# First layer's h spread by TensorE, w1 loaded in one piece per part, and tile 1's layer 1 between the minis' layers 2

**Profile.** How to read it: one execution, slowest core, us unless ns; L and a number is a source line. 1 busy time by engine, 2 the same in 40 slices (tenths; PEclk the granted TensorE clock), 3 DMA queues, 4 the chain that set the end, 5 groups by cost and what they waited for, 6 DMA issues and landing times.

```text
span 1381.6 us, 19101 instructions
## 1 busy us (share of the span) xinstructions
PE 1357.2 (98%) x6476; PEld 498.2 (36%) x6476; DVE 1187.2 (86%) x410; ACT 585.1 (42%) x1478; POOL 1191.4 (86%) x433
## 2 busy tenths in 40 slices
PE   5979999999999999999999999999999999999999
PEld 3623333333333333333333333333333333333333
DVE  5869888888888889888888888888888888888885
ACT  3434344444344344444343444444443434444422
POOL 5969889898888988898988888988989888989884
PEclk9999999999999999999999999999999999999999
DMA  7736645656545556455565455564555564555630
GB/s 230 268 84 176 183 143 141 169 141 175 163 140 158 153 145 190 144 141 163 142 169 174 131 158 159 152 174 152 140 157 151 159 181 136 146 166 145 175 69 1
DMA packets 49864, 212.14 MB, mean 154 GB/s; under 512 B 6326, under 2 KB 7606, under 8 KB 45622
## 3 DMA queue, kind: packets, MB, share of 16 engines
q1 hardware_dynamic: 44274, 203.51, 51.2%
q10 hardware_dynamic: 5572, 8.40, 2.3%
HBM read 203.49 MB, written 8.39 MB: 153 GB/s over the span
## 4 chain that ended last, share of the span: by engine, by line
PE 96%; DMA 2%; DVE 1%; ACT 1%; issue 0%; SPq 0%; ACTq 0%; DVEq 0%
PE acc_b L677 60%; PE acc_a L677 32%; PE acc_a L683 3%; DMA hrep<-h_scratch 1%; DMA hrep<-h_first_scratch 1%; DVE z L500 0%; DMA hrep<-w1t 0%; ACT h L398 0%; DVE z L517 0%; DMA h_scratch<-h 0%; DMA h_first_scratch<-h 0%; ACT operand L333 0%; DVE z L508 0%; ACT operand L346 0%; SPq L242 0%
## 5 line engine op out<-in xcount | busy, mean ns | idle before, releaser
L500 DVE TENSOR_TENSOR z<-hrep,operand 128x3072 f32<-128x3072 f32 x248 | 763.1, 3087 | 121.5 <-PE acc_b L677 59.8
L677 PE MATMUL acc_b<-z,w2s 128*64 128x512 f32 x3840 | 832.4, 594 | 5.5 <-DVE z L500 5.5
L597 POOL TENSOR_TENSOR z<-hrep,xs 128x1024 f32<-128x1024 f32 x248 | 720.2, 2928 | 96.4 <-PE acc_b L677 82.2
L333 ACT COPY operand<-xs 128x1024 f32<-128x1024 f32 x368 | 371.3, 1015 | 556.4 <-DVE z L500 307.1
L677 PEld LDWEIGHTS acc_b<-z,w2s 128*64 128x64 f32 x3840 | 295.7, 137 | 536.9 <-issue 514.1
L677 PE MATMUL acc_a<-z,w1s 128*64 128x512 f32 x1920 | 417.8, 592 | 1.6 <-DVE z L500 1.6
L500 DVE TENSOR_TENSOR z<-xs,operand 128x3072 f32<-128x3072 f32 x120 | 370.4, 3088 | 44.4 <-ACT operand L333 36.5
L597 POOL TENSOR_TENSOR z<-xs 128x1024 f32<-128x1024 f32 x120 | 349.2, 2933 | 60.3 <-PE acc_b L677 60.3
L677 PEld LDWEIGHTS acc_a<-z,w1s 128*64 128x64 f32 x1920 | 147.0, 137 | 267.0 <-issue 261.2
L364 ACT ACTIVATE h<-h 128x64 f32<-128x64 f32 x256 | 61.7, 242 | 38.5 <-issue 38.5
L398 ACT ACTIVATE h<-acc_b,bias_s 128x64 f32<-128x64 f32 x240 | 71.7, 324 | 13.5 <-PE acc_b L677 12.8
(11 more groups left out here) (45 smaller groups left out, 151.2 us busy)
## 6 DMA issues: line engine op xcount, KB each, us to landing
xs<-xp SPq DMA_DIRECT2D x248, 512.0 KB, 3.3
hrep<-h_scratch SPq DMA_DIRECT2D x31, 2048.0 KB, 13.2
h_scratch<-h ACTq DMA_DIRECT2D x62, 128.0 KB, 2.7
xs<-xp SPq DMA_DIRECT2D x16, 256.0 KB, 5.6
hrep<-h_first_scratch SPq DMA_DIRECT2D x2, 1024.0 KB, 7.9
w2s<-w SPq DMA_DIRECT2D x1, 768.0 KB, 9.6
w1s<-w SPq DMA_DIRECT2D x3, 128.0 KB, 4.3
hrep<-w1t SPq DMA_DIRECT2D x3, 128.0 KB, 5.2
```

The source lines that it names most:

```text
L333: act.copy(operand[at(s, i)[1]][:, :], xs[:, x_parity, slot, :]).then_inc(operand_ready, 1)
L500: dve.tensor_tensor(z[:, place, 0:many, :], vectors(s, i, parity, 0, many), operand[buffer][:, :].unsqueeze(1).broadcast_to((P, many, W)), ...
L597: pool.tensor_tensor(z[:, place, lo:BLK, :], vectors(s, i, parity, lo, BLK), xs[:, x_parity, slot, :].unsqueeze(1).broadcast_to((P, BLK - ...
L677: mm = pe.matmul(acc[h * FEAT:(h + 1) * FEAT, :], weights, values[:, h * T:(h + 1) * T], start=first, stop=last)
```

**Timings so far.**

| | before |
|---|---|
| median time, us | 1381.04 |
| time of the profiled execution, us | 1383.36 |
| its span, us | 1381.6 |
| PE busy, us | 1357.2 (98%) |
| DVE busy, us | 1187.2 (86%) |
| POOL busy, us | 1191.4 (86%) |
| ACT busy, us | 585.1 (42%) |
| HBM read, MB | 203.49 |

**Reference program.**

```python
x0 = x[:, :, None, :]
h = x
xs = []
for W, b in ((W1, b1), (W2, b2)):
    z = (x0 * h[:, None, :, :]).reshape(b_, f0 * f0, d)
    h = relu(einsum('oc,bcd->bod', W, z) + b[None, :, None])
    xs.append(h)
pooled = sum(concatenate(xs, axis=1), axis=2)
return pooled @ Wfc.T + bfc
```

**Change tried.** PE multiplies h of mini 0 by a selection matrix (`sel`, 0 and 1) and so puts each row on its partitions, in two PSUM tiles that serve as operands otherwise; DVE and ACT copy them into `hrep`. h of mini 1 still goes through DRAM. w1 and w1t are stacked and come in one load per part, which now stands before slot 0 of x. Layer 1 of tile 1 is done between layer 2 of mini 0 and layer 2 of mini 1. The latter takes its slots in the order of `LAST_SLOTS`; the load of tile 1's h is issued after slot 3 of tile 2. acc_a and acc_b swap their roles in the steady state.

```diff
 M = W // MINIS
 Q = T // MINIS
-LAYER2 = MINIS * ONE
-TILE1 = LAYER2 + MINIS * TWO
-PROLOGUE = TILE1 + ONE
+FIRST2 = MINIS * ONE
+TILE1 = FIRST2 + TWO
+SECOND2 = TILE1 + ONE
+PROLOGUE = SECOND2 + TWO
+LAST_SLOTS = (4, 0, 1, 2, 3, 5, 6, 7)
...
-        w1t_s = hrep[:, 1].rearrange("p c t -> p (c t)")[:, 0:(C1 + 1) * FEAT].rearrange(
-            "p (c o) -> p c o", o=FEAT)
+        w1_both = hrep[:, 1].rearrange("p c t -> p (c t)")[:, 0:(C1 + 1) * 2 * FEAT].rearrange(
+            "p (c k o) -> p c k o", k=2, o=FEAT)
         operand = [ctx.enter_context(nc.psum_tensor(f"operand{b}", [P, W], F32))
...
-            return n % RING, n % OPERANDS
+            return n % RING, operand_of(n)
+        def operand_of(n):
+            return (n if n < FIRST2 else n + 2) % OPERANDS
...
@@ -215,6 +224,10 @@
         def cols(m):
             return slice(m * M, (m + 1) * M)
+        def spread(h):
+            return operand[(2, 0)[h]][:, :].rearrange("p (b t) -> p b t", t=Q)
...
@@ -244,8 +257,7 @@
             def load_w1(part):
                 lo, hi = W1_PARTS[part]
-                sp.dma_start(w1s[:, lo:hi, :], w1[:, lo:hi, :]).then_inc(w1_loaded[part], DMA)
-                sp.dma_start(w1t_s[:, lo:hi, :], w1t[:, lo:hi, :]).then_inc(w1_loaded[part], DMA)
+                sp.dma_start(w1_both[:, lo:hi], w1[:, lo:hi]).then_inc(w1_loaded[part], DMA)
...
             load_mini(0, BLK)
+            load_w1(0)
             load_mini(0, 0)
-            load_w1(0)
             load_mini(0, 1)
             load_mini(0, BLK + 1)
             load_w1(1)
@@ -282,21 +288,26 @@
                 load_mini(1, slot)
             for slot in range(BLK + 1, SLOTS):
                 load_mini(1, slot)
+            sp.dma_start(sel_s[:, :, :], sel).then_inc(sel_loaded, DMA)
             sp.dma_start(w2s[:, 0:W2_FIRST, :], w2[:, 0:W2_FIRST, :]).then_inc(w2_loaded, DMA)
-            load_h_mini(0, h_first_stored, h_first)
             sp.dma_start(w2s[:, W2_FIRST:, :], w2[:, W2_FIRST:, :]).then_inc(w2_rest_loaded, DMA)
-            load_h_mini(1, h1_stored, h_loaded[0])
             load_slot(1, 1, BLK)
             for slot in range(BLK):
                 load_slot(1, 1, slot)
             for slot in range(BLK + 1, SLOTS):
                 load_slot(1, 1, slot)
-            for slot in range(SLOTS):
-                sp.wait_ge(zv_ready, LAYER2 + TWO + slot + 1)
-                sp.wait_ge(zg_ready, LAYER2 + TWO + slot + 1)
+            sp.wait_ge(h1_stored, STORE_DMAS * DMA)
+            sp.dma_start(h_mini(1).rearrange("p b t -> p (b t)"),
+                         mini_dram.unsqueeze(1).broadcast_to((NBLK, SHARE, BLK * M))
+                         ).then_inc(h_loaded[0], DMA)
+            for i, slot in enumerate(LAST_SLOTS):
+                sp.wait_ge(zv_ready, SECOND2 + i + 1)
+                sp.wait_ge(zg_ready, SECOND2 + i + 1)
                 load_slot(2, 0, slot)
-            load_h(1, 1, 2 * (STORE_DMAS * DMA), None)
+                if slot == BLK - 1:
+                    load_h(1, 1, 2 * (STORE_DMAS * DMA), None)
...
-                if not (fixed(n) and n < OPERANDS):
+                if fixed(n) and FIRST2 < n < FIRST2 + OPERANDS:
+                    act.wait_ge(h_copied_v, HALVES)
+                    act.wait_ge(h_copied_a, HALVES)
+                elif fixed(n) and n == FIRST2:
+                    act.wait_ge(zv_ready, n)
+                elif not (fixed(n) and n < OPERANDS):
...
             squares_mini(0)
             fill_mini(ONE, 1, BLK)
+            fill_mini(ONE + 1, 1, BLK + 1)
             act.wait_ge(weights_loaded, W_DMAS * DMA)
-            relu_mini(0, acc_a, h_first_stored)
-            for b in range(1, BLK):
-                fill_mini(ONE + b, 1, BLK + b)
+            relu_mini(0, acc_a)
+            fill_mini(ONE + 2, 1, BLK + 2)
             squares_mini(1)
-            for slot in range(TWO):
-                fill_mini(LAYER2 + slot, 0, slot)
+            fill_mini(ONE + 3, 1, BLK + 3)
+            fill_mini(FIRST2, 0, 0)
+            act.wait_ge(h_spread, 2)
+            for h in range(HALVES):
+                act.copy(h_mini(0)[:, 2:BLK, h * Q:(h + 1) * Q], spread(h)[:, 2:BLK, :]
+                         ).then_inc(h_copied_a, 1)
+            for slot in range(1, TWO):
+                fill_mini(FIRST2 + slot, 0, slot)
                 if slot == 2:
-                    relu_mini(1, acc_b, h1_stored)
+                    relu_mini(1, acc_b)
+                    act.wait_ge(h1_ready, MINIS)
+                    for h in range(HALVES):
+                        act.dma_start(mini_rows[:, h * Q:(h + 1) * Q],
+                                      h1[h * FEAT:(h + 1) * FEAT, Q:T]).then_inc(h1_stored, DMA)
                 if slot == 4:
                     pool_rows(0, 0, h1, h1_pooled)
-            act.wait_ge(h_first, DMA)
-            for slot in range(TWO):
-                fill_mini(LAYER2 + TWO + slot, 1, slot)
             fill_tile1(0)
             fill_tile1(1)
-            layer2_end(0, acc_a, TILE1)
+            squares(1, 1, BLK * DMA)
             fill_tile1(2)
-            squares(1, 1, BLK * DMA)
             fill_tile1(3)
+            for i, slot in enumerate(LAST_SLOTS):
+                fill_mini(SECOND2 + i, 1, slot)
+                if i == 2:
+                    layer1_relu(1, 1, acc_b, None)
+                if i == 4:
+                    pool_rows(0, 1, h1, h1_pooled)
             def step(s, parity, half):
...
             def sum_w1(part):
                 lo, hi = W1_PARTS[part]
                 if part == 0:
-                    dve.wait_ge(w1_loaded[0], 2 * DMA)
-                    other = w1t_s[:, lo:hi, :]
+                    dve.wait_ge(w1_loaded[0], DMA)
+                    other = w1_both[:, lo:hi, 1, :]
                 else:
                     dve.wait_ge(w1t_copied, part)
                     other = w1t_p[:, 0:hi - lo, :]
-                dve.tensor_tensor(w1s[:, lo:hi, :], w1s[:, lo:hi, :], other, ALU.add
+                dve.tensor_tensor(w1s[:, lo:hi, :], w1_both[:, lo:hi, 0, :], other, ALU.add
...
@@ -556,15 +578,20 @@
                 dve.wait_ge(x_first[1][a], DMA)
             for b in range(BLK):
                 make_mini(ONE + b, xs[:, 0, :, cols(1)])
-            dve.wait_ge(h_first, DMA)
+            dve.wait_ge(h_spread, 1)
+            for h in range(HALVES):
+                dve.tensor_copy(h_mini(0)[:, 0:2, h * Q:(h + 1) * Q], spread(h)[:, 0:2, :]
+                                ).then_inc(h_copied_v, 1)
+            dve.wait_ge(h_copied_v, HALVES)
+            dve.wait_ge(h_copied_a, HALVES)
             for slot in range(TWO):
-                make_mini(LAYER2 + slot, h_mini(0))
-            dve.wait_ge(h_loaded[0], DMA)
-            for slot in range(TWO):
-                make_mini(LAYER2 + TWO + slot, h_mini(1))
+                make_mini(FIRST2 + slot, h_mini(0))
             dve.wait_ge(xa_loaded[1], BLK * DMA)
             for b in range(BLK):
                 make_tile1(b)
+            dve.wait_ge(h_loaded[0], DMA)
+            for i in range(TWO):
+                make_mini(SECOND2 + i, h_mini(1))
...
-            pool.wait_ge(h_first, DMA)
+            pool.wait_ge(h_copied_a, HALVES)
             for slot in range(TWO):
-                make_mini(LAYER2 + slot, 0, h_mini(0), slot)
-            pool.wait_ge(h_loaded[0], DMA)
-            for slot in range(TWO):
-                make_mini(LAYER2 + TWO + slot, 1, h_mini(1), slot)
+                make_mini(FIRST2 + slot, 0, h_mini(0), slot)
             pool.wait_ge(xa_loaded[1], BLK * DMA)
             for b in range(BLK):
                 make_tile1(b)
             pool.wait_ge(zd_used, MINIS)
             neighbours(1, slice(0, W))
+            pool.wait_ge(h_loaded[0], DMA)
+            for i, slot in enumerate(LAST_SLOTS):
+                make_mini(SECOND2 + i, 1, h_mini(1), slot)
...
@@ -757,50 +784,51 @@
             first_use(3, 2).then_inc(z_used, 1)
             pe.wait_ge(gap_ready, 1)
             diagonal_mini(0, acc_a)
-            for b in range(BLK):
+            for b in range(BLK - 1):
                 use_mini(ONE + b, 1, acc_b, part1(b), b == 0, False)
+            pe.wait_ge(h1_ready, 1)
+            pe.wait_ge(sel_loaded, DMA)
+            for row in range(BLK):
+                for h in range(HALVES):
+                    mm = pe.matmul(spread(h)[:, row, :], sel_s[h * FEAT:(h + 1) * FEAT, row, :],
+                                   h1[h * FEAT:(h + 1) * FEAT, 0:Q], start=True, stop=True)
+                if row % 2:
+                    mm.then_inc(h_spread, 1)
+            use_mini(ONE + BLK - 1, 1, acc_b, part1(BLK - 1), False, False)
             diagonal_mini(1, acc_b)
-            pe.wait_ge(h1_ready, 1)
             pe.wait_ge(w2_loaded, DMA)
             for slot in range(TWO):
                 if slot * BLK == W2_FIRST:
                     pe.wait_ge(w2_rest_loaded, DMA)
```

(100 more changed lines are left out.)

**Effect.** New time over old: 0.9978, so close to no change.

The kernel after the change took 1378.66 us (median of 14 runs, 1376.98 to 1379.56) beside 1381.34 us for the kernel before (14 runs, 1379.61 to 1384.54). The ratio is 0.9978 with a 95% interval of 0.9971 to 0.9986: about 3 us faster. The profiled execution took 1377.46 us, its span is 1375.7 us, 5.9 us less than that of before.

The account below looks back on a forecast made before the run. PE was taken as the limit over most of the run, with the change acting only on the first 100 us. 0.3 + 1.7 + 2.2 + 5.5 + 2.8 - 3.5 = 9.0 us faster gave 1372.0 us, range 1368.0 to 1376.5.

Parts of the forecast that it names:

- first stop: PE's 4.17 us wait after layer 1 of both minis, forecast to shrink to about 1 us, layer 2 starting 1.7 us earlier.
- clock behind it: Lowered PE clock after a long stop, forecast to return 2.2 us after the first stop, about 2.8 us after the second.
- joined w1 load: At the start of the kernel, loading w1 jointly was forecast to bring perhaps 0.3 us.
- second stop: PE's wait in 90 to 100 us for h of tile 1; its 5.5 us of idle time was forecast to go.
- new stop: New cost at tile 2's x, whose slots 5 to 7 queue behind the h load; PE forecast to stop 3.5 us.
- clock behind that: Lowered PE clock after the stop for tile 2's x; the forecast sum held no term for it.
- The way to a slower kernel that I had named: Tile 2's x, late behind h's load, stops PE over 10 us; clock falls there and at first stop: 1384 us, slower 0.02.
- queue behind: Forecast reason for tile 2's late x: slots 5 to 7 queue behind the 13.2 us h load.

**Why the prediction was wrong.**

The forecast was 9.0 us faster, 1372.0 us, with a range of 1368.0 to 1376.5; measured were 1378.66 us and about 3 us faster. The direction was right, the size was not.

The main cause of the outcome is the place of one load. The new order of work removed the wait for h of tile 1, but the 2 MB load of this h was issued 0.75 us ahead of slot 5 of tile 2's x. That slot landed 15.06 us after its issue and PE stood for 8.0 us; then it ran at a lowered clock. With this one load moved behind the x loads, and nothing else changed, the kernel took 1368.0 us in place of 1378.7 us.

| step | forecast, us | measured, us |
|---|---|---|
| first stop, for the first mini's h | -1.7 | -3.0 |
| clock behind it | -2.2 | -2.3 |
| joined w1 load | -0.3 | not told apart |
| second stop, for tile 1's h | -5.5 | -5.5 |
| clock behind it | -2.8 | -3.2 |
| new stop, for tile 2's x | +3.5 | +8.0 |
| clock behind that | 0 | +2.0 |

The measured column compares the two profiled executions. Its terms come to -4.0 us, and with two short waits of 1.2 and 0.4 us that went too, -5.6 of the 5.9 us between the two spans.

- The first stop. The forecast was that PE, spreading h itself, starts layer 2 of the first mini 1.7 us earlier; it started 3.0 us earlier, at 29.29 us. The stop itself shrank as forecast, from 4.17 to 0.80 us, against 2.0 us of passes for the spread. The rest is a wait that the forecast had left out: PE's wait for the second mini's products fell from 2.07 to 0.80 us. It comes with the spread: with the spread alone in the old kernel it is gone, and with the new order of work but no spread it is 1.89 us. In the kernel before, DVE stood 2.79 us for an operand that ACT copied only behind Relu and the stores of h; the spread needs no such stores, and ACT makes that copy ahead of Relu. With the spread alone in the old kernel the median fell by 4.0 us.
- The clock behind the first stop. Right: 128 passes of layer 2 of the first mini take 14.03 us now, while both minis' 256 took 30.36 us before, 2.3 us more than twice that.
- The joined w1 load. PE's first product came at 7.38 us in place of 8.28 us, and PE ended layer 1 of the first mini at 17.99 us in place of 18.48 us. How much of this is the load is open: with the joined load and no spread it ended at 18.46 us, and in the run with the h load moved, whose program is the same up to there, at 17.62 us.
- The second stop. The forecast was that h of tile 1 would be there in time and that its 5.5 us of idle time and the clock would come back. This held: after the change the load had landed at 78 us, well before its first use at 90.1 us, and the 128 passes of that layer 2 took 27.47 us for 30.66 us. The two short waits, 1.2 and 0.4 us in layer 1 of tile 2, were not in the sum.
- The new stop is the step that failed. I had seen the mechanism, the slots of tile 2's x behind the h load, but priced it at 13.2 us for the h load less 8.5 us of work in between, less some 1.2 us of slack. Three things were left out. The slot lands 2.1 us after the h load, not with it: 15.1 us from its issue, 1.9 us more than was priced. From the landing to PE's first pass are 3.5 us more, for ACT's copy and DVE's products. PE had 10.5 us of work left and not 9.7 us, which gives 0.8 us back. And the stop lowered the clock, to 0.50 until 87 us: layer 1 of tile 2 took 2.0 us more in passes than the 14.8 us that it takes undisturbed in the kernel with the h load moved. A sum from the rows would have been: issue to landing 15.06 us, plus 3.48 us, less the 10.50 us that PE still had to do from the issue of slot 5 on (65.18 to 75.68 us), which is 8.04 us. The way to a slower kernel that I had named, the same late load stopping PE for over 10 us and the clock falling with it, was this mechanism, at 8.0 us; the lowered clock at the first stop, which it counted in as well, did not come. The gains without the new stop were forecast at 12.5 us, and with the h load moved out of the way the kernel is 13 us faster than before.
- My reason, "queue behind", was too narrow also. With the h load issued from ScalarE's queue, 0.8 us earlier and so ahead of one x load more, the kernel took 1380.0 us and PE stood for 9.6 us. Both queues are served by the same engines, 91 packets beside 93 in 8 us, and the h load's packets are four times as large. So the other queue did not let the x loads pass. That this is due to the size of the packets is read from these counts; no run changed the size.
- The new order of work and of loads with the joined w1 load, but without the spread, took 1382.6 us, 1.2 us more than the kernel before beside it: with the h load where it was put, that part of the change did not pay at all. The whole gain of the change is that of the spread.

**What to carry to other kernels.**

When a wait for a load is moved or removed, list the loads by the time at which they are wanted and hold this against the order in which they are issued; a large load that is wanted last but issued first can cost the loads behind it its full time (here 15.1 us for a load that takes 3.3 us). Putting it on another queue did not free the others here, since the engines are shared. And look again at the load that was moved back: here it now lands just in time. Price a late load from its issue to the first instruction of the engine that stops, with the engines between, and add the clock that a long stop costs.

**What the runs showed that I had not expected.**

- Two queues shared the DMA engines by packets and not by bytes: 91 packets with 1.49 MB beside 93 packets with 0.38 MB in the same 8 us.
- The 2 MB load of h is slow by itself: in the kernel before, with no other load under way, it took 12.7 us, 165 GB/s (2.097 MB / 12.7 us), while the x loads of the kernel after moved 408 GB/s between 78 and 80.5 us, right behind the h load. Why is open; the h load reads each row for 8 partitions.
- The lowered clock is not the same in each execution. The 14 runs of the change had mean granted clocks of 0.996 to 0.998, the 23 of before beside the experiments 0.995 to 0.998; of these, the three at 0.998 took 1378.94 to 1379.91 us, those at 0.996 1380.55 to 1382.62 us. In the 14 runs of the change the two groups overlap (1376.98 to 1379.42 us at 0.998, 1377.78 to 1379.56 us at 0.996). With the h load moved all four runs had 1.0 and lay within 1.9 us, but the seven of the spread alone, in which the second stop stays, lay within 1.1 us. So it isn't shown that a kernel without long stops scatters less. One pair of traces can show 3 us more or less than the medians do.
